# Two-layer decoder: mLSTM scores contracted over all 128 rows, with masked key copies written by GpSimd

## The chip, the cores and the metric

The kernel runs on one core of one Trainium2 chip. The metric is the device time of one execution in microseconds (us), median of the runs shown.

## The reference, cut to what matters

Two decoder layers run over x and a context, both of shape (8, 256, 128): a gated recurrence, an mLSTM cross layer, a routed feed-forward layer, then a second recurrence, a causal attention and a second routed layer. The change touches only the mLSTM cross layer of the first half. For each of 8 batches and each of 4 heads of 32 channels (`q` is the normed x, `k` and `v` are the context):

```python
log_d = jnp.where(jnp.tri(s, dtype=bool), (cs - cs.T)[1:, 1:] + ig.T, neg)
m = jnp.max(log_d, axis=-1, keepdims=True)
d = jnp.exp(log_d - m)
c = q @ (k.T / jnp.sqrt(dh)) * d
n = jnp.maximum(jnp.sum(c, axis=-1, keepdims=True), jnp.exp(-m))
return c / (n + eps) @ v
```

After it each head is scaled by the inverse root mean square of its 32 values, and the result is added to x.

## The kernel before

Channels or tokens lie on the 128 partitions. `ctxT` holds the context with its 128 channels on the partitions and the 2048 tokens (8 batches of S = 256) along the row; `XNT[1]` holds the normed x in the same way. Head h owns partitions 32h to 32h+31. Each engine has its own program, written by hand, and they meet by semaphores.

The mLSTM stage is one loop over r = 0..31, r = 4b + h for batch b and head h.

- TensorE, `b_scores(r)` (L1134 to L1153): four bf16 matmuls into a "decay" bank (L1148 to L1151: a selector over 96 rows, and the causal mask through an identity), then two fp32 matmuls into a "score" bank, L1152 with 256 moving columns and L1153 with 128. These two contract over the head's 32 rows. An fp32 matmul is recorded as two instructions. There are three decay and three score banks; from r = 3 on `b_scores(r)` waits for the exponentials and the product of r - 3. L1153 raises `b_sc`.
- ScalarE: two exponentials of the decay bank after `b_sc` (L868, L869), raising `b_dec`.
- VectorE: decay times scores (L1688), raising `b_ct`.
- TensorE again: `b_values(b)` (L1168, 16 instructions) for batch b follows r = 4(b+1) + 1, and `b_turn_values(b)` (L1177, 4 transposes) follows r = 4(b+1) + 3. L1177 raises `b_ot`.
- VectorE: after the product of r = 4b + 3, for b >= 1, `b_divide(b - 1)` (L1665 to L1673) waits for `b_ot`, divides, takes the mean square and raises `pow_asked`. `b_norm(b - 2)` (L1678 to L1681), after the product of r = 4b + 1, waits for `pow_done`.
- GpSimd (the Pool engine): earlier it makes normalisation factors (L665, L667) and `wn` (L689). Then it runs a loop over b = 0..7: wait for `pow_asked` of batch b, raise `hv` to the power -0.5 (L694), raise `pow_done`. In iteration 2 a layer-norm factor (L653) comes first.

So the request that GpSimd's iteration b answers is made by VectorE behind the product of r = 4(b+1) + 3, the last head of batch b + 1. The layer norm of token chunk 0 is woven into the loop on VectorE; chunks 1 to 3 are normed behind it, into the tile `XN`. The chunks 2 and 3 of `XN` and the tile `QM` are not in use while the loop runs.

Of the kernel before, what the change touches and what calls it, by code (L numbers as in the profile page):

```python
# [23 lines left out]
ALU = mybir.AluOpType  # L24
# [3 lines left out]
B, S, D = 8, 256, 128  # L28
P = 128
T = B * S // P  # L30
C = 4
CT = T // C
CW = CT * P
BC = CW // S
NH = 4
HD = D // NH
R = B * NH
E = 8
# [5 lines left out]
CUT = 2 * P + P  # L44
# [28 lines left out]
def _pack_columns():  # L73
    at = 0
    for name, width in (("bw", 1), ("bk", 1), ("bu", 1), ("bg", 1), ("bv", 1), ("bd", 1), ("b1", E * FK),
                        ("gq", 8), ("gk", 8), ("gv", 8), ("gbias", 1), ("thr", 1), ("rms", HD), ("bo", D),
                        ("waffT", E), ("gateT", E), ("b2", D), ("prio", E), ("one_row", 1), ("half", 2)):
        COLS[name] = (at, width)
        at += width
    return at  # L80
# [11 lines left out]
def build(nc, x, ctx_in, ctxT_in, small_in, const_in, wp_in, wu_in, wo_in, w1_in, w2_in, lw_in, aw_in, sel_in, w12_in, w3_in, out):  # L92
    es = ExitStack()
    with es:
        def sb(name, shape, dt=F32):
            return es.enter_context(nc.sbuf_tensor(name, shape, dt))

        def sem(name):
            return es.enter_context(nc.semaphore(name))
# [3 lines left out]
        XN = sb("XN", [P, T, D])  # L103
# [3 lines left out]
        ctxT = sb("ctxT", [P, T * P])  # L107
# [137 lines left out]
        KT = w_room[:].rearrange("p (m s) -> p m s", s=S)  # L245
        QT = [room.rearrange("p (m s) -> p m s", s=S) for room in (h_room[:], sel_room[:])]
        QM = sb("QM", [P, AHEAD, S])
        Va = v_room[:, 0:2 * NP * (AD + 1)].rearrange("p (n d) -> p n d", d=AD + 1)
        OV = sb("OV", [P, 2, S])
        zero_row = OV[:, 0, 0:P]  # L250
# [25 lines left out]
        def col(name):  # L276
            a, w = COLS[name]
            return small[:, a:a + w]
# [13 lines left out]
        s_ctxT = sem("s_ctxT")  # L292
# [15 lines left out]
        xnt_turned = sem("xnt_turned")  # L308
# [17 lines left out]
        b_dve = sem("b_dve")  # L326
        b_turn = sem("b_turn")
        b_turned = sem("b_turned")
        b_sc = sem("b_sc")
        b_dec = sem("b_dec")  # L330
        b_ct = sem("b_ct")
# [105 lines left out]
        def chunk_behind(b):  # L437

            c = (b - 3) // 2
            return c if b % 2 == 1 and 0 <= c < EARLY else None  # L440
# [196 lines left out]
        def _(pool):  # L637
# [22 lines left out]
            def scale_and_offset(c):  # L660
                ln_count[0] += 1
                pow_count[0] += 1
                pool.wait_ge(var_ready, ln_count[0])
                t0, t1 = c * CT, (c + 1) * CT
                pool.tensor_tensor(rstd[:, t0:t1], vareps[:, t0:t1], power[:, 0:1].to_broadcast([P, CT]), ALU.pow).then_inc(a_pow, 1)  # L665
                pool.wait_ge(a_pow, pow_count[0])
                pool.tensor_tensor(offset[:, t0:t1], neg_mean[:, t0:t1], rstd[:, t0:t1], ALU.mult).then_inc(rstd_ready, 1)  # L667
# [12 lines left out]
            for n, g in enumerate((col("gq"), gkv[:])):  # L680
                z = zpad[:, n, :].rearrange("p (b s) -> p b s", s=68)
                for k in range(2):
                    last = pool.tensor_copy(z[:, :, 32 * k:32 * k + 4],
                                            g[:, 4 * k:4 * k + 4].unsqueeze(1).to_broadcast([P, B, 4]))
            last.then_inc(b_pad, 1)
            for c in range(C):
                scale_and_offset(c)
            pool.wait_ge(c_wsum, 1)
            pool.tensor_tensor(wn[:], wsum[:], power[:, 1:2].to_broadcast([P, E]), ALU.pow)  # L689
            for b in range(B):  # L690
                if chunk_behind(b + 1) is not None:
                    rstd_of(chunk_behind(b + 1))
                pool.wait_ge(pow_asked, b + 1)
                pool.tensor_tensor(hv[:], hv2[:], power[:, 0:1].to_broadcast([P, 2 * NH]), ALU.pow).then_inc(pow_done, 1)  # L694
# [35 lines left out]
            for step in range(LAST):  # L730
                v = set_at(step, AT_J)
                if v is not None:
                    pool.wait_ge(e_p, v + 1)
                    for n in problems_of(v):
                        cells = pT[:, v % RING, n % 3, :].rearrange("p (a c) -> p a c", c=P)[:, 0::2, :]
                        last = pool.affine_select(cells, cells, [[0, 2], [1, P]], ALU.is_ge, 0.0, base=0, channel_multiplier=-1)  # L736
# [4 lines left out]
                for i in range(T):  # L741

                    h = part_at(step, AT_SEND + i)
# [274 lines left out]
        def _(pe):  # L1018
# [105 lines left out]
            xt = XNT[1]  # L1124
# [3 lines left out]
            for n, src in enumerate((g_b, g_e)):  # L1128
                for i in range(2):
                    at = (2 * n + i) * R  # L1130
                    last = pe.transpose(ps[2][:, at:at + R], src[:, i * P:(i + 1) * P], ident[0:R, 0:R])
            last.then_inc(b_turn, 1)

            def b_scores(r):  # L1134
                b, h = divmod(r, NH)
                row = slice(HD * h, HD * h + HD)
                i0 = b * S
                if r == 0:
                    pe.wait_ge(b_turned, 1)
                    pe.wait_ge(c_wsum, 1)  # L1140
                    pe.wait_ge(e_kvc, B)
                    pe.wait_ge(s_sel, 16)
                    pe.wait_ge(b_dve, 3)
                if r >= 3:
                    pe.wait_ge(b_dec, r - 2)
                    pe.wait_ge(b_ct, r - 2)
                dk, sk = ps[DECAY_BANK[r % 3]], ps[SCORE_BANK[r % 3]]
                pe.matmul(dk[:, 0:S], sel[:, r, :], gp[:], start=True, stop=False)  # L1148
                pe.matmul(dk[:, 0:P], ident_b[:], neg_ji_b[:], start=False, stop=True)
                pe.matmul(dk[:, S:CUT], sel[:, r, :], gp[:, P:S], start=True, stop=False)  # L1150
                pe.matmul(dk[:, S:CUT], ident_b[:], neg_ji_b[:], start=False, stop=True)  # L1151
                pe.matmul(sk[:, 0:S], ctxT[row, i0:i0 + P], xt[row, i0:i0 + S], start=True, stop=True)  # L1152
                pe.matmul(sk[:, S:CUT], ctxT[row, i0 + P:i0 + S], xt[row, i0 + P:i0 + S], start=True, stop=True).then_inc(b_sc, 1)  # L1153

            def b_values(b):

# [33 lines left out]
            xt = XNT[0]  # L1190
            for c in range(C):
# [5 lines left out]
                for t in range(c * CT, (c + 1) * CT):  # L1197
                    last = pe.matmul(ps[2][:, t * E:(t + 1) * E], xt[:, t * P:(t + 1) * P], col("waffT"), start=True, stop=True)
# [4 lines left out]
            for e in range(E):  # L1203
                for k in range(FK):
                    last = pe.matmul(ps[6][0:E, 0:D], gz[:, e, k, :], w2[:, e, k, :], start=(e == 0 and k == 0),
                                     stop=(e == E - 1 and k == FK - 1))
# [4 lines left out]
            for c in range(C):  # L1211
                if c >= 2:
                    pe.wait_ge(c_turned, c - 1)
                for src, bank in ((aff, 2 + 2 * (c % 2)), (oh, 3 + 2 * (c % 2))):
                    for i in range(CT):
                        last = pe.transpose(ps[bank][0:E, i * P:(i + 1) * P], src[:, c * CT + i, :], ident)
# [14 lines left out]
            for c in range(C):  # L1231
                if c >= 2:
                    pe.wait_ge(c_turned, C + c - 1)
                for i in range(CT):
                    last = pe.transpose(ps[2 + c % 2][0:E, i * P:(i + 1) * P], ndisp[:, c * CT + i, :], ident)
                last.then_inc(c_turn, 1)
            pe.wait_ge(c_g0c, 1)
            for c in range(C):
# [3 lines left out]
                for i in range(CT):  # L1242
# [3 lines left out]
                    last = pe.matmul(o, ones[0:E, :], col("b2")[0:E, :], start=False, stop=True)  # L1246
# [154 lines left out]
            for step in range(LAST):  # L1401
# [7 lines left out]
                if v is not None:  # L1409
# [6 lines left out]
                    for n in problems_of(v):  # L1416
                        m, rows, q = place_of(n)
                        last = pe.matmul(ps[3 + n % 3][:, S:CUT], KT[rows, m, P:S], QM[rows, m % AHEAD, P:S], start=True, stop=True)  # L1418
                    last.then_inc(e_j, 1)
                m = slot_at(step, AT_PV)  # L1420
                if m is not None:
                    f = next_fill("pv", m)
                    pe.wait_ge(e_causal, last_set(m) + 1)
                    for i in range(2):
                        for j in range(OG):
# [3 lines left out]
                            last = pe.matmul(o, w, pT[:, n // 3 % RING, n % 3, i * S:CUT if i else S], start=(i == 0), stop=(i == 1))  # L1429
                    last.then_inc(e_turn, 1)  # L1430
                m = slot_at(step, AT_GROUP)
                if m is not None:
                    f = next_fill("group", m)
                    wait_read(pe, fill_of["pv", m])
                    for i in range(2):
                        last = pe.transpose(fill_bank(f)[:, i * P:(i + 1) * P], OV[:, m % 2, i * P:(i + 1) * P], ident)
                    last.then_inc(e_turn, 1)
                b = batch_at(step, AT_OUT)
                if b is not None:
                    f = next_fill("out", b)  # L1440
                    pe.wait_ge(e_ot[b % 2], 16 * (b // 2 + 1))
                    for i in range(2):
                        last = pe.transpose(fill_bank(f)[:, i * P:(i + 1) * P], Otm[:, b % 2, i, :], ident)
                    last.then_inc(e_turn, 1)
                b = batch_at(step, AT_Y)
# [78 lines left out]
        def _(dve):  # L1524
# [185 lines left out]


            dve.wait_ge(e_kvd, 16 * B)
            for c in range(EARLY, C):
                dve.wait_ge(b_num, 2 * BC * (c + 1))
                layer_norm(c)
# [417 lines left out]
```

## Time and profile before

| | us |
|---|---|
| median of three runs | 656.17 |
| lowest and highest run | 649.85 and 659.21 |
| the profiled execution | 652.94 |
| its span, first to last instruction | 651.1 |
| TensorE busy in it | 516.3 (79%) |
| VectorE busy | 343.9 (53%) |
| ScalarE busy | 244.4 (38%) |
| GpSimd busy | 196.4 (30%) |

All times in the rows are read from one profiled execution and count from its first instruction. Shares of busy time are means over stages that have different limits; the mLSTM loop is about 61 us of the span, from 58.3 to 118.9 us. "PE" is TensorE's matmuls, "PEld" its weight loads, "DVE" VectorE, "ACT" ScalarE, "POOL" GpSimd. "PEclk" is the granted TensorE clock, 1.00 for 2.4 GHz and 0.50 for 1.2 GHz; one of the two holds at any moment.

### The profile page before, as it was taken

The page shows a single profiled execution, that of the slowest core. Times are in us where ns is not written, and L with a number is a line of the kernel's source. Part 1 is how long each engine was busy: PE and PEld are TensorE (multiplying, and loading weights), DVE is VectorE, ACT ScalarE, POOL GpSimd, SP SyncE. Part 2 cuts the span into 40 slices and gives each one's busy share as a digit, 9 for nine tenths or more (in the row PEclk, how much of TensorE's full clock was granted, in tenths as well). Part 3 has the DMA queues.
Part 4 walks back from the last instruction along what each step waited for, and adds up shares of the span by engine and source line. Part 5 has one row for each costly group of instructions (what it writes and reads, how often), then busy time and mean ns, then how long its engine had stood idle before and what let it go on. Part 6 is the DMA issues. An engine that isn't in the chain of part 4 may idle for free.

```text
span 651.1 us, 13416 instructions
## 1 busy us (share of the span) xinstructions
PE 516.3 (79%) x4880; PEld 394.8 (61%) x4880; DVE 343.9 (53%) x1109; ACT 244.4 (38%) x522; POOL 196.4 (30%) x292
## 2 busy tenths in 40 slices
PE   3787999758872899687879999899969567799960
PEld 1455777445452799543656666666645367799960
DVE  3744388452660133156633666656682456666672
ACT  4745354343110566545442444334323223233310
POOL 5411122221037000471102333323325632417513
PEclk9997799758565799978995999999975579799995
DMA  9994000000001971110400011111102151144422
GB/s 293 266 319 132 1 2 1 2 1 1 0 18 49 125 67 50 43 38 2 173 25 0 3 19 17 18 18 18 18 3 33 48 126 50 41 114 121 109 72 78
DMA packets 117743, 40.87 MB, mean 63 GB/s; under 512 B 76880, under 2 KB 115152, under 8 KB 116944
## 3 DMA queue, kind: packets, MB, share of 16 engines
q1 hardware_dynamic: 114464, 33.52, 21.9%
q0 software_dynamic: 3072, 6.30, 3.3%
q8 instruction: 41, 0.67, 0.4%
q10 hardware_dynamic: 144, 0.19, 0.1%
q14 instruction: 22, 0.18, 0.1%
HBM read 23.68 MB, written 16.32 MB: 61 GB/s over the span
## 4 chain that ended last, share of the span: by engine, by line
PE 62%; DVE 14%; ACT 6%; POOL 6%; issue 6%; DMA 4%; DVEq 0%; POOLq 0%; ACTq 0%
PE bank L1502 7%; PE bank L1367 4%; PE bank L1518 4%; PE bank L1152 3%; PE bank L1263 3%; PE bank L1324 3%; PE bank L1274 3%; PE bank L1429 3%; PE bank L1415 3%; PE bank L1350 3%; PE bank L1309 2%; DVE first_max_of L1964 2%; POOL slot_rows L703 2%; PE bank L1225 2%; PE bank L1168 2%
## 5 line engine op out<-in xcount | busy, mean ns | idle before, releaser
L969 ACT ACTIVATE score_room<-bank 128x1152 f32<-128x1152 f32 (+1 forms) x43 | 48.3, 1123 | 105.2 <-PE bank L1418 105.2
L736 POOL TENSOR_SCALAR_AFFINE_SELECT score_room<-score_room 128x256 f32<-128x256 f32 x128 | 48.0, 407 | 126.5 <-ACT score_room L969 126.4
L1502 PE MATMUL bank<-sel_room 128*128 128x128 f32 x424 | 60.5, 288 | 1.6 <-issue 1.5
L1502 PEld LDWEIGHTS bank<-sel_room 128*128 128x128 f32 x424 | 54.4, 201 | 3.9 <-issue 2.1
L1951 DVE TENSOR_REDUCE first_max_of<-bank 128x3 f32<-128x384 f32 (+1 forms) x43 | 23.9, 555 | 54.9 <-PE bank L1370 54.9
L758 POOL DMA_INDIRECT w_room<-part_outputs,f_rows x32 | 31.6, 986 | 40.4 <-DMA part_outputs<-sel_room 31.6
L750 POOL DMA_INDIRECT part_rows<-XN,f_rows x32 | 31.6, 987 | 36.8 <-DVE f_rows L1914 28.5
L1013 ACT ACTIVATE h_room<-bank 128x256 f32<-128x256 f32 x53 | 20.3, 383 | 54.2 <-PE bank L1502 54.2
L1964 DVE TENSOR_REDUCE first_max_of<-bank 128x3 f32<-128x768 f32 (+1 forms) x43 | 40.6, 944 | 0.0
L1518 PE MATMUL bank<-ctxT,h_room 128*128 x212 | 34.7, 288 | 7.4 <-DVE h_room L2018 7.0
L714 POOL DMA_INDIRECT XN<-slot_outputs,from_row x16 | 15.8, 986 | 61.4 <-DMA slot_outputs<-XNT 57.2
L1518 PEld LDWEIGHTS bank<-ctxT,h_room 128*128 128x128 f32 x212 | 28.7, 197 | 9.2 <-issue 8.6
L1429 PE MATMUL bank<-score_room,v_room 128*32 128x128 f32 (+1 forms) x512 | 31.2, 367 | 3.6 <-POOL score_room L736 3.6
L1936 DVE COPY sel_room<-scan_room 128x512 f32 x53 | 23.3, 440 | 20.3 <-issue 17.2
L1350 PE MATMUL bank<-neg_ij_b,ident_b 128*128 128x256 bf16 x128 | 23.1, 292 | 13.8 <-DVE first_max_of L1964 11.7
L1415 PE MATMUL bank<-QM,w_room 32*128 32x256 f32 x256 | 33.1, 461 | 0.9 <-ACT score_room L969 0.9
L905 ACT ACTIVATE h_room<-bank,scan_room 128x128 f32<-128x128 f32 x92 | 26.3, 370 | 13.7 <-DVE scan_room L1814 8.4
L2018 DVE TENSOR_TENSOR h_room<-bank,h_room 128x256 f32<-128x256 f32 x53 | 22.4, 423 | 15.8 <-ACT h_room L1013 9.4
L1812 DVE COPY scan_room<-w_room 128x512 f32 x23 | 9.9, 432 | 39.3 <-ACT h_room L905 37.4
L703 POOL DMA_INDIRECT slot_rows<-XN,to_row x16 | 15.7, 981 | 44.6 <-DVE to_row L1800 40.0
L694 POOL TENSOR_TENSOR hv<-hv,power 128x8 f32<-128x8 f32 x8 | 13.1, 1634 | 52.5 <-DVE hv L1673 52.5
L1688 DVE SCALAR_TENSOR_TENSOR score_room<-bank,h_room 128x384 f32<-128x384 f32 x32 | 17.4, 555 | 20.0 <-ACT h_room L869 20.0
(300 smaller groups left out, 1200.7 us busy)
## 6 DMA issues: line engine op xcount, KB each, us to landing
w_room<-in_w SPq DMA_DIRECT2D x2, 2048.0 KB, 11.6
part_outputs<-sel_room SPq DMA_DIRECT2D x11, 256.0 KB, 2.4
scan_room<-in_w SPq DMA_DIRECT2D x1, 2048.0 KB, 8.4
part_rows<-OV SPq DMA_DIRECT2D x2, 960.0 KB, 9.3
w_room<-part_rows SPq DMA_DIRECT2D x6, 256.0 KB, 4.4
slot_rows<-OV SPq DMA_DIRECT2D x1, 1472.0 KB, 16.7
part_rows<-OV SPq DMA_DIRECT2D x1, 1472.0 KB, 7.6
score_room<-slot_rows SPq DMA_DIRECT2D x5, 256.0 KB, 4.9
```

The source lines that it names most:

```text
L703: pool.indirect_dma_start(out=xg_d, out_offset=bass.IndirectOffsetOnAxis(ap=to_row[:, t:t + 1], axis=0), in_=XN[:, t, :], in_offset=None). ...
L736: last = pool.affine_select(cells, cells, [[0, 2], [1, P]], ALU.is_ge, 0.0, base=0, channel_multiplier=-1)
L750: pool.indirect_dma_start(out=f_xg_d[h], out_offset=bass.IndirectOffsetOnAxis(ap=f_rows[:, j, t:t + 1], axis=0), in_=XN[:, t, :], in_offse ...
L758: pool.indirect_dma_start(out=f_back_rows[:, j, t, :], out_offset=None, in_=f_y_d[h], in_offset=bass.IndirectOffsetOnAxis(ap=f_rows[:, j, ...
L905: last = act.activation(hS[:, n % 2, k, :], ps[2 + n % 2][:, k * P:(k + 1) * P], ACT.Gelu, bias=b1_now[:, n % 2, k:k + 1])
L969: act.activation(pT[:, v % RING, 0:n, :], banks(3, n)[:, :, 0:CUT], ACT.Exp, scale=-float(AD) ** -0.5).then_inc(e_p, 1)
L1350: pe.matmul(cells, ident_b[:], neg_ij_b[:].unsqueeze(1).to_broadcast([P, 2, P]), start=True, stop=False, skip_group_check=True)
L1415: pe.matmul(ps[3 + n % 3][:, 0:S], KT[rows, m, 0:P], QM[rows, m % AHEAD, :], start=True, stop=True)
L1429: last = pe.matmul(o, w, pT[:, n // 3 % RING, n % 3, i * S:CUT if i else S], start=(i == 0), stop=(i == 1))
L1502: last = pe.matmul(ps[n % 2][:, k * P:(k + 1) * P], w12_now[:, n % 2, k * P:(k + 1) * P], turned, start=True, stop=True)
L1518: last = pe.matmul(ps[3 + group % 2][:, (m % CT) * P:(m % CT + 1) * P], f_hS[:, n % 2, GH + k, :], w3[:, bass.ds(e, 1), k, :], start=(k == ...
L1964: dve.tensor_reduce(best[:, :, AD + 1], banks(0, n)[:, :, P:CUT], AX.X, ALU.max).then_inc(e_max, 1)
```

## The change

GpSimd writes, for each batch, four copies of the 256 context columns, one for each head: the context times a column of ones on that head's partitions and zeros on the others (`head`, packed with the small inputs). The two score matmuls take the copy as the stationary operand and all 128 rows of the normed x as the moving one. Two buffers alternate: `QM` for even batches and the chunks 2 and 3 of `XN` for odd ones. GpSimd writes the copies of batches 0 and 1 ahead of `wn`, and those of batch b + 1 at the top of iteration b of its loop, from b = 1 on. TensorE waits for `b_keys` at the first head of each batch; GpSimd waits, ahead of writing a buffer, until the scores that read it last are done. VectorE waits for all scores ahead of norming chunk 1, since `XN` held copies.

```diff
+        head_keys = [QM[:], XN[:, 2 * CT:, :].rearrange("p (h i) d -> p h (i d)", i=2)]
...
+            def spread_keys(b):
+
+                if b >= 2:
+                    pool.wait_ge(b_sc, NH * (b - 1))
+                for h in range(NH):
+                    last = pool.tensor_scalar(head_keys[b % 2][:, h, :], ctxT[:, b * S:(b + 1) * S], col("head")[:, h:h + 1], None, ALU.mult)
+                last.then_inc(b_keys, 1)
+
+            pool.wait_ge(s_ctxT, 16)
+            spread_keys(0)
+            pool.wait_ge(xnt_turned, 2 * C)
+            spread_keys(1)
             pool.wait_ge(c_wsum, 1)
             pool.tensor_tensor(wn[:], wsum[:], power[:, 1:2].to_broadcast([P, E]), ALU.pow)
             for b in range(B):
+                if b >= 1 and b + 1 < B:
+                    spread_keys(b + 1)
                 if chunk_behind(b + 1) is not None:
                     rstd_of(chunk_behind(b + 1))
                 pool.wait_ge(pow_asked, b + 1)
...
-                row = slice(HD * h, HD * h + HD)
+                keys = head_keys[b % 2][:, h, :]
                 i0 = b * S
+                if h == 0:
+                    pe.wait_ge(b_keys, b + 1)
...
-                pe.matmul(sk[:, 0:S], ctxT[row, i0:i0 + P], xt[row, i0:i0 + S], start=True, stop=True)
-                pe.matmul(sk[:, S:CUT], ctxT[row, i0 + P:i0 + S], xt[row, i0 + P:i0 + S], start=True, stop=True).then_inc(b_sc, 1)
+                pe.matmul(sk[:, 0:S], keys[:, 0:P], xt[:, i0:i0 + S], start=True, stop=True)
+                pe.matmul(sk[:, S:CUT], keys[:, P:S], xt[:, i0 + P:i0 + S], start=True, stop=True).then_inc(b_sc, 1)
...
             dve.wait_ge(e_kvd, 16 * B)
+            dve.wait_ge(b_sc, R)
             for c in range(EARLY, C):
```

## Rows read from the trace of the kernel before

**Rows 1.** Windows; length, busy us (instructions) per engine, clock, DMA share, GB/s.
```profile
core 0: us, PE busy (x) PEld busy (x) DVE busy (x) ACT busy (x) POOL busy (x), PEclk, DMA share, GB/s
58.30:60.20 1.90, 1.90 (x14) 1.45 (x15) 0.00 (x0) 0.55 (x2) 1.58 (x1) 1.00 0.65 191
60.20:65.70 5.50, 5.50 (x21) 3.83 (x20) 1.67 (x3) 1.65 (x5) 0.00 (x0) 0.50 0.00 0
65.70:73.80 8.10, 8.10 (x37) 5.41 (x38) 1.67 (x3) 2.19 (x6) 0.00 (x0) 0.50 0.01 2
...
76.40:111.40 35.00, 35.00 (x266) 26.50 (x265) 28.51 (x84) 17.21 (x46) 9.17 (x6) 1.00 0.00 1
111.40:118.20 6.80, 6.80 (x33) 4.47 (x32) 4.21 (x13) 1.46 (x4) 1.63 (x1) 0.50 0.00 0
...
128.50:148.40 19.90, 8.76 (x36) 7.47 (x36) 8.84 (x44) 8.43 (x36) 6.77 (x5) 0.50 0.00 0
148.40:152.30 3.90, 3.85 (x19) 2.41 (x20) 2.85 (x9) 0.00 (x0) 0.78 (x1) 0.50 0.00 0
152.30:157.50 5.20, 5.20 (x48) 4.13 (x46) 0.56 (x2) 0.00 (x0) 0.00 (x0) 1.00 0.02 3
```

**Rows 2.** Chain that ended last, in the mLSTM loop; start us, us, what.
```profile
58.27 0.27 PE bank L1148
...
65.69 0.32 PE bank L1148
...
67.91 0.32 PE bank L1148
...
70.13 2.76 PE bank L1168 x16
...
75.78 0.59 PE bank L1177 x4
76.37 0.11 PE bank L1148
...
82.65 0.59 PE bank L1177 x4
83.24 0.11 PE bank L1148
...
84.37 0.21 PE bank L1148
...
84.76 0.62 PE bank L1152 x2
85.39 0.22 PE bank L1153 x2
85.61 1.45 PE bank L1168 x16
...
118.95 0.47 issue
```

**Rows 3.** Timeline of the handover from batch 2 to 3; start us, us, engine and instruction.
```profile
82.69 0.47 ACT L868 ACTIVATE h_room<-bank,bT 128x256 f32<-128x256 f32 x1
...
83.45 0.56 DVE L1688 SCALAR_TENSOR_TENSOR score_room<-bank,h_room 128x384 f32<-128x384 f32 x1 [0.19 <-ACT h_room L869]
...
85.93 0.17 DVE L1673 TENSOR_SCALAR hv<-hv 128x8 f32<-128x8 f32 x1
...
86.18 1.63 POOL L694 TENSOR_TENSOR hv<-hv,power 128x8 f32<-128x8 f32 x1 [5.24 <-DVE hv L1673]
```

**Rows 4.** Groups by line and form, GpSimd; count | busy us, mean ns | idle before.
```profile
L736 POOL TENSOR_SCALAR_AFFINE_SELECT score_room<-score_room 128x256 f32<-128x256 f32 x128 | 48.0, 407 | 126.5 <-ACT score_room L969 126.4
...
L676 POOL TENSOR_TENSOR X<-X,small 128x512 f32<-128x512 f32 x4 | 5.0, 1271 | 4.1 <-ACT XN L780 4.1
...
L689 POOL TENSOR_TENSOR wn<-wsum,power 128x8 f32<-128x8 f32 x1 | 1.6, 1633 | 14.5 <-DVE wsum L1657 14.5
```

More of the change, by code:

```diff
@@ L76, in _pack_columns @@
                         ("gq", 8), ("gk", 8), ("gv", 8), ("gbias", 1), ("thr", 1), ("rms", HD), ("bo", D),
-                        ("waffT", E), ("gateT", E), ("b2", D), ("prio", E), ("one_row", 1), ("half", 2)):
+                        ("waffT", E), ("gateT", E), ("b2", D), ("prio", E), ("one_row", 1), ("half", 2), ("head", NH)):
         COLS[name] = (at, width)
@@ L328, in build @@
         b_turned = sem("b_turned")
+        b_keys = sem("b_keys")
         b_sc = sem("b_sc")
@@ L2099 @@
     put("one_row", (np.arange(P) % OW // 2 == AD // 2).astype(np.float32)[:, None])
+    put("head", (np.arange(P)[:, None] // HD == np.arange(NH)[None, :]).astype(np.float32))
     put("half", (np.arange(P)[:, None] % OW == AD + np.arange(2)[None, :]).astype(np.float32))
```

## The prediction, made before the changed kernel was run

> **What bounds the kernel now.** I read the windows first, then the chain that ended last, then the timeline around one handover between batches, and last the groups of GpSimd. The reader is to see in the windows that TensorE is busy without a gap through the mLSTM loop: 35.00 of 35.00 us between 76.4 and 111.4, while VectorE has 28.51 and GpSimd 9.17 [rows 1]. The loop runs from 58.3 to 118.9 us, and the chain of it is matmuls alone [rows 2]. So time taken off TensorE comes off the span, as long as no other engine is waited for. The windows also show the granted clock: 1.00 for most of the loop, but 0.50 from 60.2 to 73.8 and from 111.4 to 118.2, although TensorE was busy throughout both [rows 1]. The chain gives the price of a batch at either level. At 1.00 batch 2 takes 82.65 - 76.37 = 6.28 us from its first score instruction to its last, and a head 85.61 - 84.37 = 1.24 us. At 0.50 a head takes 67.91 - 65.69 = 2.22 us and the 16 instructions of L1168 take 2.76 us instead of 1.45 [rows 2].
>
> **The matmuls.** Nothing is removed from TensorE: the same six matmuls a head, with 128 rows instead of 32. The gain can only lie in the switch between the two shapes. The 128-column pair L1153 takes 0.22 us, 0.11 a pass, so the pair L1152 with twice the columns should take 0.43; it takes 0.62, 0.19 more, and it is the first 32-row work behind 96- and 128-row work. L1148 takes 0.21 behind L1153 but 0.11 behind the 128-row transposes L1177, 0.10 less [rows 2]. The two together, 0.29 us a head, are the upper bound; nothing is the lower. I take 0.24, near the upper end, because both excesses stand exactly at a change of row count, and keep 0.05 for an fp32 weight load behind a short bf16 matmul. The page "TensorEngine Tiling (Array Packing)" of the Trainium skill, section "Key Properties", says that changing the tiling mode drains the engine; the two excesses are at those places, and by it the whole 0.29 would go, 0.3 us a batch beyond my 0.24.
>
> With 0.24 a batch takes 6.28 - 0.96 = 5.3 us at 1.00. At 0.50 it was 4 x 2.22 + 2.76 = 11.6; I take off 1.3 (the excess grows less than the clock falls) and have 10.3. The 32 heads give 7.7 us if nothing else changes.
>
> **The clock.** In the loop of before 32-row scores ran for 13.6 us without a gap before the clock rose, and it fell again at 111.4 with TensorE busy. Elsewhere, with 128-row matmuls (L1205) starting at 148.4 behind a stretch with 8.76 of 19.90 us busy, it rose 3.9 us later [rows 1]. If full-row scores act as L1205 does, each start behind a pause costs 3.9 us at 0.50. That does 3.9 x 5.3/10.3 = 2.0 us of work and so costs 1.9.
>
> **Where GpSimd writes the copies.** This decides. The copies of batches 0 and 1 are hidden: GpSimd stands idle 14.5 us ahead of `wn` [rows 4], which covers 8 copies. The copies of batch b + 1, though, stand at the top of iteration b, behind the power of iteration b - 1. That power is asked by `b_divide(b - 1)`, which VectorE runs behind the product of r = 4b + 3, the last head of batch b. So they are written not a batch ahead, but after batch b has ended: the keys of batch 2 follow `b_divide(0)`, which follows r = 7, and r = 8 waits for them. It is no deadlock, since nothing in that line needs r = 8. But it makes a chain out of what ran side by side.
>
> Its length comes from the handover between batches 2 and 3. The last score of batch 2 ends at 82.65 [rows 2]. Then come the exponentials of r = 11 (82.69), the product (83.45), and the seven small instructions up to L1673; the power starts at 86.18 [rows 3]: 3.53 us after the scores' end. The power takes 1.63 us. Then four copies of 128x256. The trace has no such multiply on GpSimd. The nearest rows are a one-input select of the same shape, 0.41 us, and a two-input add of twice the columns, 1.27 us [rows 4]; so one is 0.41 at least, and 1.27 is an upper bound with a factor of two in columns on top. I take 0.45, close to the select, which also reads one tensor: 1.8 us for four. With 0.1 for two semaphores the next batch starts 3.53 + 1.63 + 1.8 + 0.1 = 7.1 us after the last one's scores end. Before, it was the 0.59 us of L1177 [rows 2], which now hides in the wait. The page "GPSIMD Engine Reference" of the Trainium skill, section "Engine selection", warns against elementwise work on this engine but calls one-input operations roughly line-rate. No row here has that multiply; by it 0.45 stands and the copies are not the trouble.
>
> Behind the waiting matmul on TensorE stands its whole in-order program: the batch's four heads and `b_values(b - 1)`. ScalarE waits for `b_sc`, VectorE for `b_dec`, and GpSimd for the next `pow_asked`. So nobody works ahead during the wait, and VectorE's layer norm of chunk 0 merely falls into the pauses. The six batches 2 to 7 wait.
>
> The waits for `b_sc` in GpSimd and ahead of chunk 1 on VectorE cost nothing: the scores they name are long done when the order of the program gets there. The `head` columns widen one small load by four columns, nothing.
>
> **The sum.** Batches 0 and 1 have no wait: 8 heads of 1.0 and one L1168 of 1.45 make 9.4 us, plus 1.9 for a clock that falls at 60.2 and rises 3.9 us later. Their scores end at 58.3 + 9.4 + 1.9 = 69.6 instead of 75.8. Each of the next six takes 7.1 of handover, 5.3 of work and between 1.9 and 5.0 for the clock. TensorE works 0.6 us in each wait, the sort of stretch behind which the clock stood at 0.50. I take 2.4, a little over the one row of a rise: 14.8 us a batch. The last score then ends at 69.6 + 6 x 14.8 = 158.4 instead of 118.9, 39.5 us later. What follows is the same and starts later. Against the profiled execution's own 652.9 us (span 651.1) that is 692.4. The median of the runs shown is 3.2 above that execution, so the forecast for the median is 656.2 + 39.5, about 695 us.
>
> **The rivals.**
> - *Forecast, 0.74*: as above, 695. Its own range: handover 6.9 to 7.5, clock cost 1.5 to 3.4 a batch, so 13.7 to 16.2 a batch: 69.6 + 6 x 13.7 = 151.8 gives 689, 69.6 + 6 x 16.2 = 166.8 gives 704.
> - *The clock never rises, 0.10*: full rows act as the 32-row scores did up to 73.8, or the pauses keep it low. The first two batches end at 58.3 + 1.9 + 14.6 = 74.8 (7.5 us of work at 0.50), each further one takes 7.1 + 10.3 = 17.4: 179.2, 60.3 later, 717. For it speaks that TensorE is idle half the time; against it the rise 3.9 us into L1205.
> - *Full rows save nothing, 0.06*: heads stay at 1.24 and the clock as forecast. The first two batches end at 58.3 + 11.4 + 1.9 = 71.6, a further one takes 7.1 + 6.3 + 2.4 = 15.8: 166.4, 47.5 later, 704. The page "TensorE: Matmul & The Clock Gate" of the Trainium skill, section "Why this matters for your kernels", says a matmul with 32 rows takes the same time as one with 128; by that rule alone this rival holds, and the excess of 0.19 us on L1152 speaks against reading it so.
> - *Dear copies, 0.04*: 1.27 us each. Handover 10.4, six times 3.3 more: 715.
> - *No wait, faster, 0.03*: GpSimd gets to the copies before the batch ahead of them ends. Then a batch takes 5.3 + 0.6, the last score ends at 69.6 + 6 x 5.9 = 105.0, 13.9 earlier: 642. VectorE, with 28.51 us in 35, 5.6 in a batch of 6.87, would just keep up. It decides only if the power is answered before the last head's scores end, that is if the request came 5.2 us earlier than the rows have it. The program's order speaks against it.
> - *A short wait, within 2%, 0.03*: the end moves by under 13 us, so a batch takes under (118.9 + 13 - 69.6)/6 = 10.4 and the handover under 5.1 even with the clock at 1.00. But the product, the divide and the power alone take 5.2.
>
> **How the numbers follow.** About 2%, 13 us, is what a measurement here can tell from no change. Slower by more than that: 0.94, the first four. Same 0.03, faster 0.03. The range leaves out the two last (0.06), half of the rival that the clock never rises, and holds 4 us of the runs' own spread at the low end: 684 to 716.
>
> **What the profile would show.** 32 multiplies on GpSimd, the first 8 ahead of `wn` and six groups of four, each directly behind a power. On TensorE six idle stretches of 6 to 7 us ahead of L1148, released by GpSimd. In the chain that ended last, DVE, POOL and PE in turn between 70 and 158 us. L1152's pair at 1.00 near 0.43 us. GpSimd's group of copies near 0.45 us each, and the clock at 0.50 for some 4 us behind each wait. What would make it wrong: copies started before the power of the batch ahead, which the order forbids unless I misread who asks for it, or a multiply far dearer than the select.

## The result, and the profile after

The changed kernel takes 712.35 us in the median of 10 runs (708.82 to 719.97), the kernel before 658.5 us in 10 (648.11 to 664.17). The ratio is 1.0899, with a 95% interval of 1.0836 to 1.0961: 9% slower. Some executions of either kernel fall into a slower state, so every ratio here compares the faster ones alone and is not the quotient of the two medians. The direction and the mechanism are the forecast ones and the median lies inside the range of 684 to 716, but 8 us above the forecast's own 689 to 704. The loss is 53.9 us by the medians and 56.8 by the spans of the two profiled executions, against the 39.5 us forecast.

The profiled execution took 709.64 us. The page, its first lines:

```profile
span 707.9 us, 13449 instructions
## 1 busy us (share of the span) xinstructions
PE 520.4 (74%) x4880; PEld 402.2 (57%) x4880; DVE 345.5 (49%) x1109; ACT 244.0 (34%) x522; POOL 226.0 (32%) x324
```

GpSimd has 32 instructions and 29.6 us more than before; TensorE has the same number. Line numbers move: L1148 to L1153 are now L1167 to L1172, L1168 is L1187, L1177 is L1196, L1688 is L1707, L694 is L711, and the copies are L696.

Windows of the changed kernel (columns as in [rows 1]), with the whole loop in the fourth row and what follows in the fifth:

```profile
56.30:62.30 6.00, 6.00 (x26) 5.02 (x27) 1.12 (x2) 1.54 (x5) 1.51 (x1) 0.50 0.19 55
...
68.80:77.80 9.00, 0.49 (x6) 0.25 (x4) 3.00 (x9) 0.93 (x4) 5.24 (x5) 0.71 0.00 0
77.80:82.80 5.00, 5.00 (x22) 3.85 (x24) 0.74 (x2) 1.47 (x4) 0.00 (x0) 0.50 0.00 0
...
56.30:171.30 115.00, 62.48 (x394) 50.07 (x395) 37.45 (x103) 25.23 (x69) 34.14 (x32) 0.71 0.01 3
171.30:707.90 536.60, 422.97 (x4330) 330.47 (x4328) 276.25 (x885) 185.03 (x385) 165.83 (x246) 0.82 0.21 45
```

The same two stretches of the kernel before, the loop and what follows:

```profile
58.30:120.10 61.80, 61.80 (x393) 45.17 (x393) 36.62 (x103) 26.04 (x69) 12.38 (x8) 0.83 0.02 7
120.10:651.00 530.90, 416.94 (x4331) 326.47 (x4330) 275.49 (x885) 184.54 (x385) 165.35 (x246) 0.83 0.21 46
```

The reader is to see that the loop has grown from 61.8 to 115.0 us, 53.2 of the span's 56.8, and that TensorE's busy time in it is the same, 61.8 and 62.5 us. It was gapless before and is idle for 52.5 us now. One of the six gaps is the row 68.8 to 77.8, with 0.49 us of work in 9.00.

The chain that ended last, over the handover from batch 2 to batch 3 (start us, us, what), where [rows 2] had matmuls alone:

```profile
84.64 0.23 PE bank L1172 x2
...
86.00 0.49 ACT h_room L885
86.49 0.27 ACT h_room L886
...
86.78 0.56 DVE score_room L1707
...
87.89 0.43 DVE hh L1688
...
88.35 0.43 DVE hq L1690
...
88.81 0.43 DVE hv L1691
...
89.52 1.66 POOL hv L711
91.18 3.62 POOL XN L696 x4
94.80 0.05 issue
94.85 0.40 PE bank L1167
```

The chain leaves TensorE and runs through exponentials, product, divide, power and the four copies, and only then returns to L1167, the first head of batch 3. The waits of the loop name the same releaser (who waited for whom: total us, times, longest):

```profile
POOL hv L711 <- DVE hv L1692: 73.9, 7, 14.7
...
PE bank L1167 <- POOL QM L696: 26.5, 3, 9.5
PE bank L1167 <- POOL XN L696: 26.0, 3, 8.9
```

Six waits, three on each buffer, make 52.5 us, all of TensorE's idle time. In turn GpSimd waits for VectorE's request: no engine works ahead of another.

Where the rest went: the loop began 2.0 us earlier than before (at 56.3 us; before at 58.3, in the ten experiments below at 58.5 to 59.6), and what lies behind it took 5.7 us more, 536.6 against 530.9. No run explains these 5.7 us. But in the profiles of the ten experiments below, all with the same program behind the loop but for one norm in e8, this stretch took 530.9 to 536.9 us with no visible relation to the change in the loop, so I take both for the spread of one execution. Most of it arose in the attention part: the stretch from 355 to 488 us of before is the one from 408 to 545 here, 137 us instead of 133, at a mean clock of 0.94 instead of 0.96. Why the clock fell more often there stays open.

### The profile page after: what moved, and what is told of

Read it like the earlier page. It is cut to its first block, busy times and chain, and to the rows that moved or that the text cites. A ratio compares the mean times of both kernels' runs of the same rounds, so it can differ in the third digit from the quotient of the medians.

```text
span 707.9 us, 13449 instructions
## 1 busy us (share of the span) xinstructions
PE 520.4 (74%) x4880; PEld 402.2 (57%) x4880; DVE 345.5 (49%) x1109; ACT 244.0 (34%) x522; POOL 226.0 (32%) x324
## 4 chain that ended last, share of the span: by engine, by line
PE 56%; DVE 16%; POOL 10%; ACT 7%; issue 6%; DMA 4%; DVEq 0%; POOLq 0%; ACTq 0%
PE bank L1521 7%; PE bank L1386 4%; PE bank L1537 3%; PE bank L1343 3%; PE bank L1282 3%; PE bank L1448 3%; PE bank L1293 3%; PE bank L1434 3%; PE bank L1171 3%; PE bank L1369 2%; PE bank L1328 2%; DVE first_max_of L1984 2%; POOL slot_rows L720 2%; POOL hv L711 2%; PE bank L1244 2%
## 5 line engine op out<-in xcount | busy, mean ns | idle before, releaser
L1521 PE MATMUL bank<-sel_room 128*128 128x128 f32 x424 | 60.3, 288 | 1.6 <-issue 1.5
L1707 DVE SCALAR_TENSOR_TENSOR score_room<-bank,h_room 128x384 f32<-128x384 f32 x32 | 17.8, 558 | 76.4 <-ACT h_room L886 74.8
L1167 PE MATMUL bank<-gp,sel_room 96*128 96x256 bf16 x32 | 11.0, 343 | 53.7 <-POOL QM L696 26.5
L885 ACT ACTIVATE h_room<-bank,bT 128x256 f32<-128x256 f32 x32 | 15.2, 475 | 75.9 <-PE bank L1172 75.9
L711 POOL TENSOR_TENSOR hv<-hv,power 128x8 f32<-128x8 f32 x8 | 13.2, 1652 | 77.5 <-DVE hv L1692 77.5
L1167 PEld LDWEIGHTS bank<-gp,sel_room 96*128 96x128 bf16 x32 | 3.7, 114 | 56.4 <-POOL QM L696 27.2
```

Source lines behind the costliest of these rows:

```text
L1521: last = pe.matmul(ps[n % 2][:, k * P:(k + 1) * P], w12_now[:, n % 2, k * P:(k + 1) * P], turned, start=True, stop=True)
```

## The experiments

From each trace the start of a batch is that of its first score instruction and its end the recorded end of its last. In this measure a full-clock batch of the kernel before takes 6.45 us and a handover 0.42.

**e1, the copies two batches ahead.** The work is the same; only its place in GpSimd's order moves.

```diff
             pool.tensor_tensor(wn[:], wsum[:], power[:, 1:2].to_broadcast([P, E]), ALU.pow)
+            spread_keys(2)
             for b in range(B):
-                if b >= 1 and b + 1 < B:
-                    spread_keys(b + 1)
+                if b + 3 < B:
+                    spread_keys(b + 3)
```

> The copies of batch b + 3 are written at the top of iteration b (those of batch 2 behind wn), so that each group of four lies ahead of the power of the batch two before it and not behind the power of the batch just ended. Theory A (the whole loss is the chain divide, power, copies in each handover): the handover falls from 9.0 us to about 0.5, a batch of scores takes about 5.4 us, the loop some 45 us instead of 115, and the time is about 14 us (2%) under the kernel before. Rival B (the copies themselves slow VectorE or TensorE down by working beside them): a batch keeps over 6.3 us, and the time is no better than before. Rival C (GpSimd becomes the bound: 3.6 us of copies and 1.6 of power in a batch): handovers of 0.5 to 1.5 us stay, time 5 to 12 us under before.

Measured: 643.66 us against 656.14, ratio 0.9858 (0.9814 to 0.9902). From batch 1 on all handovers are 0.27 us and batches take 5.70 to 7.40; the loop takes 50.5 us. Its window, and GpSimd's timeline for two turns (start us, us, instruction, idle before it):

```profile
59.60:110.10 50.50, 46.59 (x394) 39.16 (x395) 37.11 (x102) 25.39 (x69) 35.49 (x32) 1.00 0.03 8
```

```profile
69.38 3.79 POOL L696 TENSOR_SCALAR XN<-ctxT,small 128x256 f32<-128x256 f32 x4 [1.90 <-PE bank L1173]
73.28 1.66 POOL L712 TENSOR_TENSOR hv<-hv,power 128x8 f32<-128x8 f32 x1
75.35 3.80 POOL L696 TENSOR_SCALAR QM<-ctxT,small 128x256 f32<-128x256 f32 x4 [0.41 <-PE bank L1173]
79.72 1.67 POOL L712 TENSOR_TENSOR hv<-hv,power 128x8 f32<-128x8 f32 x1 [0.57 <-DVE hv L1693]
```

The copies now start when a batch's scores end and lie ahead of the power. So the whole loss, and more, was the place of the copies. The loop's gain on before is 11.3 us. The clock is 1.00 throughout, while the loop of before has it at 0.50 for 20.5 us. Theory A holds for the handovers and roughly for the time, though the loop was expected at some 45 us. Rival C fell. Rival B is right in part: four copies take 3.8 to 4.0 us here instead of 3.6, and batches 3 to 6 take 6.35 to 7.40.

**e2, no copies in the loop.**

```diff
-                if b >= 1 and b + 1 < B:
-                    spread_keys(b + 1)
...
-                    pe.wait_ge(b_keys, b + 1)
+                    pe.wait_ge(b_keys, min(b, 1) + 1)
```

> No copies are written in the loop: the keys of batches 0 and 1 serve all later batches, so the scores of batches 2 to 7 are computed from other batches' keys (left out: 24 copies and their waits). Full-row matmuls without any wait. Theory A: a head at the full clock 1.00 us, a batch 5.4 to 5.9 us, time 14 us under before. Rival (ScalarE or VectorE bound the loop once TensorE is faster): heads at 1.00 but TensorE idle inside batches, time only 5 to 10 us under before. Rival (the full-row shape is worth nothing but the clock): heads at 1.24.

Measured: 643.31 us, ratio 0.9831 (0.9774 to 0.9887); loop 48.5 us, batches 5.70 to 6.99 from batch 1 on, the clock 1.00 throughout. The chain over one head, from one score pair to the next (start us, us, what):

```profile
64.06 0.49 PE bank L1169 x2
64.55 0.22 PE bank L1170 x2
64.77 0.11 PE bank L1165
...
65.06 0.49 PE bank L1169 x2
```

A head takes 65.06 - 64.06 = 1.00 us. Theory A holds for the heads, and the rival that another engine then bounds the loop holds for batches 4 to 6, which are long here too (6.35 to 6.99). The copies that e1 hides thus cost it 2 us of loop. They stretch batch 3 from 5.73 to 6.35 us, and are not the main thing that stretches the batches behind it.

**e3, 32-row scores, the waits kept.** The diff to the changed kernel puts back the two old matmuls:

```diff
-                keys = head_keys[b % 2][:, h, :]
+                row = slice(HD * h, HD * h + HD)
...
-                pe.matmul(sk[:, 0:S], keys[:, 0:P], xt[:, i0:i0 + S], start=True, stop=True)
+                pe.matmul(sk[:, 0:S], ctxT[row, i0:i0 + P], xt[row, i0:i0 + S], start=True, stop=True)
```

> The changed kernel with the two score matmuls on 32 rows again, the copies still written and still waited for: the waits alone. Theory A: handovers of 9.0 us as in the changed kernel, a head 1.24 us at the full clock, loop longer than the changed kernel's by 32 x 0.24 = 7.7 us at the full clock, time 8 to 12 us above the changed kernel; if the clock also stays low longer with 32 rows, up to 25 us above. Rival (the matmuls' shape made part of the loss): time at or below the changed kernel.

Measured: 735.8 us, ratio to before 1.1281 (1.1212 to 1.135), 23 us over the changed kernel, at the upper end of what was expected. The window of its loop:

```profile
59.10:199.50 140.40, 92.25 (x393) 62.55 (x394) 37.50 (x103) 26.09 (x69) 34.14 (x32) 0.53 0.01 3
```

Handovers are 8.8 to 9.4 us as in the changed kernel, but the granted clock averages 0.53: in the first pause it falls at 78.2 and stays at 0.50 until 197.7. Batches 2 to 6 take 11.71 us each, wholly at 1.2 GHz, where the changed kernel's take 7.6 to 8.1. With pauses of equal length the clock is back 4 to 5 us into each batch with full-row scores. With 32-row scores it does not come back in batches 2 to 6, and only 8.6 us into the last batch.

**e4, three more copies a group**, into a spare tile.

```diff
                 for h in range(NH):
+                    if b >= 2 and h < 3:
+                        pool.tensor_scalar(spare_keys[:, h, :], ctxT[:, b * S:(b + 1) * S], col("head")[:, h:h + 1], None, ALU.mult)
```

> The changed kernel with three more copies into a spare tile in each group from batch 2 on. Theory A (each copy of 0.91 us in a handover is paid in full): 6 x 3 x 0.91 = 16.3 us more, about 726 us in its own run. Rival (part of it is hidden behind the divide or by a clock that is low anyway): under 10 us more.

Measured: 725.68 us in one run, 13.3 above the changed kernel's median, and 16.0 by the spans (723.9 and 707.9). Handovers grow from 9.0 to 11.7 us, 2.7 = 3 x 0.9, which is 16.1 us in six. That is the evidence; the equally good agreement of the spans is partly luck, since the later batches took 2.7 us more here and the first two 2.9 us less. A copy in this place is paid in full.

**e5, the form of the copy**, by batch, in the changed kernel:

```diff
+                    if b == 3:
+                        last = pool.tensor_scalar(dst, keys, 1.0, None, ALU.mult)
+                    elif b == 4:
+                        last = pool.tensor_copy(dst, keys)
+                    elif b == 5:
+                        last = pool.tensor_tensor(dst, keys, own.to_broadcast([P, S]), ALU.mult)
+                    elif b == 6:
+                        last = pool.affine_select(dst, keys, [[0, S]], ALU.is_ge, 0.0, base=-HD * h, channel_multiplier=1)
+                    elif b == 7:
+                        last = pool.tensor_scalar(dst[:, 0:P], keys[:, 0:P], own, None, ALU.mult)
```

> The changed kernel with another instruction for the copies of each later batch, four of each: batch 3 a multiply by the constant 1.0 instead of the column of the head, batch 4 a plain copy, batch 5 a two-input multiply by the broadcast column, batch 6 the select of the attention part, batch 7 the multiply by the column over 128 instead of 256 columns (the masks of batches 3, 4, 6 and half of 7 are left out). Theory A (the multiply by a per-partition column of 0.91 us is a price of that form): constant, copy and select take about 0.41 us, the two-input multiply 0.6 to 0.7, the half-width one about 0.5. Rival (the price is that of the place: the tile, or work beside it): all of 256 columns take 0.9 us.

Measured: 698.61 us in one run. GpSimd's timeline, each row four instructions:

```profile
74.22 3.63 POOL L708 TENSOR_SCALAR QM<-ctxT,small 128x256 f32<-128x256 f32 x4
...
90.88 3.30 POOL L698 TENSOR_SCALAR XN<-ctxT 128x256 f32<-128x256 f32 x4
...
108.44 1.42 POOL L700 COPY QM<-ctxT 128x256 f32<-128x256 f32 x4
...
124.25 2.32 POOL L702 TENSOR_TENSOR XN<-ctxT,small 128x256 f32<-128x256 f32 x4
...
139.14 1.48 POOL L704 TENSOR_SCALAR_AFFINE_SELECT QM<-ctxT 128x256 f32<-128x256 f32 x4
...
154.66 2.35 POOL L706 TENSOR_SCALAR XN<-ctxT,small 128x128 f32<-128x128 f32 x4
```

One instruction: 0.91 us by the column, 0.83 by a constant, 0.36 the plain copy, 0.58 the two-input multiply, 0.37 the select, 0.59 the column over half the width. Theory A fell for the constant: it is not the column that is dear but this multiply itself. The rival fell too: the place is the same and a select takes 0.37. By the half-width row the multiply costs 0.27 us and 2.5 ns a column. The two-input form computes the same product and is a third cheaper. TensorE's waits confirm the prices: against the changed kernel's handovers of 8.99, 9.89, 9.34, 8.99 and 8.99 us, those ahead of batches 3 to 7 take 8.65, 7.64, 7.98, 6.77 and 7.68, each shorter by four times the difference in price to within 0.1 us.

**e6, the copies one step earlier**: `spread_keys(b + 2)` at the top of iteration b.

```diff
-                if b >= 1 and b + 1 < B:
-                    spread_keys(b + 1)
+                if b + 2 < B:
+                    spread_keys(b + 2)
```

> The copies of batch b + 2 at the top of iteration b: one power earlier than in the changed kernel, one later than in the first experiment. They still start behind a power, the one asked at the end of batch b, and are needed at the end of batch b + 1. Theory A: copies are ready 8.9 us behind the scores' end of batch b; a batch takes 5.5, so every handover keeps some 2 us, two batches take 5.6 + 8.9 = 14.5; the loop takes about 54 us, 3 us more than in the first experiment, and the time is about 9 to 10 us under before. Rival (one step earlier is all that is needed): equal to the first experiment.

Measured: 656.65 us against 658.22, ratio 1.0016 (0.9975 to 1.0056), no gain that can be told. The pauses were foreseen, 2 us a batch on average; they came as one of 3.44 or 4.05 us in every second handover. Their price was not. The chain at the first (start us, us, what):

```profile
72.43 1.66 POOL hv L711
74.10 4.05 POOL XN L696 x4
78.15 0.05 issue
78.19 0.39 PE bank L1167
78.58 0.11 PE bank L1168
```

After two of the three pauses the clock was at 0.50, for 10.2 us in all. Batches 3 and 5 took 7.35 and 8.69 us, and the loop 60.5 instead of the 54 expected.

**e7, keys by DMA.** GpSimd has only the powers; SyncE loads the 32-row blocks onto the zeros that stand in the buffers.

```diff
+            for b in range(2, B):
+                sp.wait_ge(b_sc, NH * (b - 1))
+                for h in range(NH):
+                    rows = slice(HD * h, HD * h + HD)
+                    sp.dma_start(head_keys[b % 2][rows, h, :], ctxT_in[rows, b * S:(b + 1) * S]).then_inc(b_loaded[b % 2], 16)
             sp.wait_ge(c_sent, 16 * T)
```

> The keys of batches 2 to 7 come from memory: the buffers keep the zeros of the first two groups of copies, and SyncE loads only the four blocks of 32 rows, issued as soon as the buffer is free. GpSimd has only the powers in the loop. Theory A (in the first experiment VectorE is what TensorE waits for in batches 3 to 6): same as the first experiment and as the one without copies, 643 us. Rival (GpSimd's copies cost VectorE something by working beside it): 2 to 4 us less than the first experiment. Rival (the loads are late): handovers of 1 us or more.

Measured: 643.38 us, ratio 0.9818 (0.9758 to 0.9878), loop 48.5 us, handovers 0.27. Its interval lies below 1 as that of e1 does, with a gain of 1.8% against 1.4%, and the two can't be told apart in time; in the loop it has the 2 us of e2.

**e8, e1 without the woven norm**: `EARLY = 0` instead of 1.

> The first experiment's kernel with the layer norm of chunk 0 behind the loop instead of woven into VectorE's part of it. Theory A (batches 3 to 6 of the first experiment take 6.3 to 7.4 us instead of 5.7 because VectorE carries the norm): those batches fall to 5.7 to 5.9 us, the loop to 46 or 47 us, and the norm of about 4 us comes back behind the loop, so the time stays within 2 us of the first experiment. Rival (ScalarE or the power is what is waited for): batches stay at over 6.3 us and the time rises by about 4 us.

Measured: 642.09 us, ratio 0.9829 (0.9729 to 0.9929), loop 47.7 us. Batches 4 and 5 fall from 7.26 and 7.40 to 6.08 and 6.15 us, and what follows the loop takes 534.3 us instead of 532.1, which is within its spread. So VectorE's norm explained the longest batches. Batches of 6.1 remain where 5.70 is TensorE's own time. That part has another cause; batch 3 stays at 6.35 us, and e2, without copies, has it at 5.73. In this stretch (75 to 104 us) VectorE waits for the power and TensorE for VectorE's product:

```profile
DVE hq L1698 <- POOL hv L712: 3.3, 4, 1.0
...
PE bank L1168 <- DVE score_room L1708: 1.3, 4, 0.5
```

TensorE's wait for the product was 2.9 us in five waits in e1. With TensorE at 5.7 us a batch, VectorE's line of product, divide, power and norm is then the likely limit; no run takes it apart further, so that part is not shown.

**e9, scores over 64 rows.** e7 with the rows of a pair of heads as the contraction; the zeros in the copy still mask the other head.

```diff
-                keys = head_keys[b % 2][:, h, :]
+                half = slice(h // 2 * 2 * HD, (h // 2 + 1) * 2 * HD)
+                keys = head_keys[b % 2][half, h, :]
```

> The kernel with keys loaded by DMA (no waits), but the two score matmuls contract over the 64 rows of a pair of heads instead of 128. It separates the switch of shape from the rows. Theory A (every change of row count costs, whatever the count; and the clock is held by how many rows the matmuls use): heads go back to about 1.23 us at the full clock, and the clock may fall once or not at all, so the loop takes 53 to 62 us. Rival (only 32-row matmuls pay for the switch): heads stay at 1.00 us and the loop at 48.5 us.

Measured: 653.71 us, ratio 0.9974 (0.9922 to 1.0027). Window of the loop, and the chain over two heads, where [rows 2] had the same figures:

```profile
58.50:117.30 58.80, 58.80 (x393) 43.52 (x394) 36.61 (x103) 26.14 (x69) 12.35 (x8) 0.88 0.08 20
```

```profile
83.48 0.11 PE bank L1175
...
84.61 0.21 PE bank L1175
...
85.00 0.63 PE bank L1179 x2
85.63 0.22 PE bank L1180 x2
```

A head takes 1.24 us again, the pair 0.63, the first matmul behind it 0.21: with 64 rows the excess is what it was with 32. The clock stood at 0.50 from 60.3 to 74.0 as before, with TensorE busy throughout; it did not fall again at the end of the loop, where before it did at 111.4.

So the two effects can be priced apart. The loop of before has 20.5 us at 0.50, where a head takes 2.22 us instead of 1.24. An estimate from these figures is that 20.5 x (1 - 1.24/2.22) = 9 of the 13.3 us that e7 gains in the loop are the clock's. The rest, some 4 us, is mainly the 0.24 us a head, less about 2 us for which TensorE is idle in e7.

**e10, the place of the wait, with copies that cost nothing.** e2, and in addition:

```diff
+                    if b >= 2:
+                        pe.wait_ge(pow_done, b - 1)
```

> No copies in the loop (batches 2 to 7 use the keys of batches 0 and 1, so their scores are of other batches), but the first head of batch b + 1 waits for the power of batch b - 1, as it does in effect in the changed kernel: the place of the wait with copies that cost nothing. Theory A (the place alone makes it slower, the price of the copies only adds): handovers of 3.5 + 1.63 + 0.1 = 5.3 us, the clock still falls in each, batches 7 to 8 us; the loop about 89 us, time 22 to 26 us under the changed kernel and 25 to 35 us over before. Rival (with a shorter pause the clock stays up): batches 5.5 us, loop about 75 us, time 10 to 15 us over before.

Measured: 685.8 us, ratio 1.046 (1.0376 to 1.0544), handovers of 5.39 us (6.31 and 5.73 at two), batches of 7.8 to 8.2, loop 94.3 us instead of the 89 expected:

```profile
59.50:153.80 94.30, 63.33 (x394) 50.74 (x395) 37.44 (x103) 25.23 (x69) 12.31 (x8) 0.75 0.01 4
```

So 27 us of the loss come without any copy. The rest is the copies': 26.6 us by the medians (712.35 - 685.8), 21.0 by the spans of the profiled executions (707.9 and 686.9). The second fits their own 6 x 3.63 = 21.8. The batches are no longer in the changed kernel than here (7.9 us against 8.0 in the mean), so the copies cost nothing through the clock, though its loop has 67.5 us at 0.50 and this one 47.0: the difference falls into the pauses. No cheaper copy would have saved this order.

## Why the prediction was right or wrong

**That each batch would wait for the power of the one before: right**, and shown by moving it (e1), by waiting with nothing to write (e10), and by lengthening it (e4).

**The handover's length before the copies, 3.53 + 1.63 + 0.1 = 5.3 us: right.** e10 has 5.39 in four of six, and the changed kernel 8.95 to 8.99 less 3.63 of copies in four of six. VectorE's woven norm (`stats`, `mv` and `XN` L1571) stands in the chain of the other two and lengthens them by 0.9 and 0.35 us, where the prediction had it merely fall into the pauses.

**The copies, 0.45 us each: wrong, and this is the step that failed.** The prediction chose the select of [rows 4] as the nearest row, because it reads one tensor. The multiply took 0.91. Six times 4 x 0.46 make 11.0 us, most of the miss of 56.8 - 39.5 = 17.3. The rival of dear copies, at 1.27 each, gave 715 and came nearest to the time, with a chance of 0.04; but its price is nearly as far off on the other side (0.36 us too high, against 0.46 too low) and comes near for no good reason: e5 has the two-input multiply of this shape at 0.58. Neither row was of the right kind, and the price should have been put between the two. The page "GPSIMD Engine Reference" of the Trainium skill, section "Engine selection", calls GpSimd roughly line-rate for one-input operations and about twice as slow as VectorE for two-input ones, by which "the copies are not the trouble". For this multiply e5 doesn't bear that out: among the one-input forms a copy takes 0.36 us and the multiply 0.83 to 0.91, dearer than the two-input one.

**A head at 1.00 us: right.** e2's heads are 1.00 at the full clock, against 1.24, and the changed kernel's 1.9 against 2.22 at the half. The next head's first matmul takes 0.11 instead of 0.21, as forecast, and the first score pair 0.49 instead of 0.62, where 0.43 was looked for; the 0.05 that the sum kept back is what remains. (The whole 0.29 would have been 0.2 us a batch beyond the 0.24, not the 0.3 of the prediction.) e9 shows that it is not the small row count: scores over 64 rows cost as much as over 32. The selectors over 96 rows stand between 128-row matmuls in every kernel and cost nothing there (0.06 us each, like their neighbours), so it is not every difference in rows either. The page "TensorEngine Tiling (Array Packing)" of the Trainium skill, section "Key Properties", says that a change of tiling mode drains the engine; the trace agrees as to the cost, with 0.24 us a head for the two changes. The rival that full rows save nothing is out.

**The clock: right in size.** A batch was to take 5.3 + 2.4 = 7.7 us; the six took 7.63 to 8.07, mean 7.9. A batch at the full clock takes 5.70 in the measure used here (e2), so the clock's part is 2.2. That the clock returns with full-row scores is shown by the pair of the changed kernel and e3. The rival that it never rises is nearly what e3 does: the rows, not the pauses alone, decide. The sum also had the clock fall at 60.2 with full rows as it had with 32. In e1, e2, e7 and e8 it stayed at 1.00 from before the loop to its end; in the changed kernel and e10 it was low at the start because it had fallen ahead of the loop, for about 10 us instead of the 3.4 of the other runs, and why is open.

**The sum.** Forecast for the loop were 158.4 - 58.3 = 100.1 us; it took 115.0. Per later batch 14.8 were forecast and (171.29 - 68.84)/6 = 17.1 measured: 1.84 from the copies, 0.4 from the batches and from the woven norm in two handovers. The six make 13.7 us. The first two batches took 12.6 instead of 11.3, since the clock was already at 0.50 when they began (52.1 to 62.3): 1.3 more, 14.9 in all before rounding. Two smaller errors: the row "118.95 0.47 issue" is the end of r = 30, since the chain leaves TensorE there, and the loop of before really ended at 120.1, which takes 1.2 off the forecast; and behind the loop 5.7 us came in, less 2.0 ahead of it. 39.5 - 1.2 + 14.9 + 5.7 - 2.0 = 56.9, against spans that differ by 56.8.

**The faster rival**, -13.9 us if the copies came in time, came near as a price: e1 has -12.5, e7 -14.8, each between medians, and about -9 and -12 by the ratios of 0.9858 and 0.9818. That is partly luck. Batches took up to 7.40 and 6.99 us where 5.3 was put, since VectorE did not keep up as it was said to. Against that, the clock never fell in the loop, for which 1.9 us had been put, and the loop of before ended 1.2 us later than read.

## What to carry to other kernels

"A batch ahead" is a statement about time, not about indices: where one engine's in-order program holds both a service that others ask for (the power) and the preparation of the next round, the preparation starts when the last request has been answered. Ask who issues that request and when, for each item ahead of the new one. Here the same 24 instructions stand in a kernel that is 9% slower, in one that gains 1.4% when they are two iterations earlier, and in one that gains nothing when they are one iteration earlier. The pause costs more than its length, since TensorE's clock comes back 4.1 to 5.0 us into the work behind it. Where an instruction's price is not in the trace, a row of another operation of the same shape is not its price (0.37 us for the select, 0.91 for the multiply): take the wide range into the sum.

## What the runs showed of the hardware that was not expected

- GpSimd's multiply of 128x256 fp32 by a column or a constant takes 0.91 and 0.83 us, its two-input multiply of the same shape 0.58, its copy 0.36 and its select 0.37 (e5).
- Matmuls over 64 rows between 128-row ones take as long as over 32 (0.63 us for the pair of 256 columns; 0.49 over 128), and a head goes from 1.24 to 1.00 us only with 128 (e9, e2). Matmuls over 96 rows between 128-row ones show no such cost: 0.06 us each at 128 columns, like those beside them (e2, e9).
- A TensorE that is busy without a gap can be granted 0.50 and stay there: 13.7 us in the kernel before and in e9. In e3, with 9 us pauses between batches of 11.7 us without a gap, it stayed there from 78.2 to 197.7. With full rows the same loop had 1.00 throughout (e1, e2, e7, e8), and after a 9 us pause the clock came back 4.1 to 5.0 us into the dense work of each batch (the changed kernel).
